# Heads at eight partitions in the distance attention, and normalisations and routing tail of the second loop on GpSimd

## The chip, the cores and the metric

The kernel runs on one core of a Trainium2 chip. The metric is the device time of one execution in microseconds; less is better. A core has TensorE (PE; its weight loads are listed as PEld), VectorE (DVE), ScalarE (ACT), GpSimd (POOL) and SyncE (SP, which issues the DMAs). Each engine works through its own queue in order; engines wait for each other only by semaphores.

## What is computed

The reference is a tower of five blocks over 128 sequences of 128 tokens with 64 joints, cut here to what the change touches:

```
h = tok(x)                                  # three 5-tap convolutions with layer norms, then a projection to 64
h = h + distance_attention(layernorm(h))    # 8 heads of 8, over 64 causal sequences of 256 (here: pairs)
h = h + moe(layernorm(h))                   # top 2 of 8 experts, gelu
h = h + window_attention(layernorm(h))      # 4 heads of 64, window 16, rotary
h = h + routed_mlp(layernorm(h))            # one of 16 experts by sequence, two layers

# distance_attention, for each of the 8 heads
scores = q @ k.T / sqrt(8)                            # masked
p_     = softmax(scores) * mask
dist   = sqrt(clip((p_.sum(-1) - cumsum(p_)) * pos))
scores = scores * clip(exp(dist * -softplus(gamma)))  # masked again
out    = softmax(scores) @ v                          # row 0 set to zero

# moe, for each token
probs = softmax(tokens @ router); w, e = top2(probs); w = w / sum(w)
out = tokens + sum of w_e * (gelu(tokens @ w1[e] + b1[e]) @ w2[e] + b2[e])
```

The inputs are float32.

## The kernel before

The work is cut into 64 pairs of sequences. Two loops run one after the other, each over all pairs: `token_attention_stage` (loop 1, names beginning with ta_) makes the convolutions and the distance attention, `layer_stage` (loop 2, names with ly_) the experts, the window attention and the routed layer. Between them a pair's hidden state stays on the chip in h_all; only the input pairs, one expert's weights for each pair and the results move by DMA inside the loops.

Both loops are software pipelines written by hand. Each engine has one function `body(t, par, live)`: a list of steps in a fixed order, where a step under `live(d)` handles pair t - d. `each_pair` writes out the first bodies (12 in loop 1, 20 in loop 2; the peel), then a hardware loop with four bodies in each round, and then the drain. A body of loop 1 reaches back 8 pairs, one of loop 2 reaches back 12. `after(engine, semaphore, count)` is a wait; `freed` waits until the readers of a shared PSUM bank are done. What stands later in a body of an engine can't start before what stands ahead of it.

Loop 1, the steps that matter here. TensorE: the three convolutions (L693, L702, L733, L754, L764, L784, L798), the projections to V (L771, L773), K (L778) and Q (L794), the mask products that add minus infinity (L806, L808, in bf16 through an identity), the scores (L812), the transposes of the probabilities and the product with V. For K and Q each head has 32 of the 128 partitions of its own, of which 8 carry numbers, in two groups of four heads; so the projections are 256 columns wide for each group, and a score product contracts over 128 partitions. ScalarE copies K into KT for each of the four partition groups (L644), and Q into QT. VectorE: maxima, differences, the scan from the right (L453), the reciprocal and the distance product (L469), the second maximum, the attention output (L490, L493, L497), and the layer norms of the convolutions. GpSimd: the product of the distances with the reciprocals (L357, 512 and 1024 columns), and a copy into h_all (L352).

Loop 2. TensorE: expert layers (L1375 up, L1323 and L1325 down), the combination weights spread over the experts (L1299), the window attention (L1312 projection, L1345 and L1350 product with V, L1368 scores, L1382 output), the routed layer, and transposes. VectorE does everything elementwise: three normalisations (tok at L1098, x at L1105, rx_ at L1131, two instructions each), the routing tail (L1148 to L1176: weights of the two experts, spread over eight columns, and split into three bf16 parts), the Gelu product (L1006), the rotary parts and more. GpSimd has four additions in a body (weff, hAb, hBb, hres). ScalarE has the Gelu, which needs a table load ahead of it and one behind it.

```
def each_pair(eng, depth, body, unroll=2, peel=0):
    for t in range(peel):
        body(t, t % unroll, lambda d, t=t: 0 <= t - d)
    with eng.Fori(peel, PAIRS - unroll + 1, unroll) as i:
        for k in range(unroll):
            body(i + k if k else i, k, lambda d: True)
```

Of the kernel before, what the change touches and what calls it, by code (L numbers as in the profile page):

```python
# [13 lines left out]
BF16 = mybir.dt.bfloat16  # L14
I32 = mybir.dt.int32
ALU = mybir.AluOpType
# [5 lines left out]
HALF = T // 2  # L22
# [119 lines left out]
def token_attention_stage(st, c):  # L142
# [37 lines left out]
    waug = sb("waug", [65, 576])  # L180
# [3 lines left out]
    maskl, maskh = sb("maskl", [128, SL], BF16), sb("maskh", [128, 512], BF16)  # L184
# [7 lines left out]
    QT = sb("QT", [128, 2, 2 * T])  # L192
    KT = sb("KT", [128, 2, 4, 2 * T])
# [49 lines left out]
    with ExitStack() as first:  # L243
        def sb1(n, s, dt=F32):
            return st.sb("ta1_" + n, s, dt, first)

        wraw, lnw, lnb_sel = sb1("wraw", [65, 576]), sb1("lnw", [65, 1]), sb1("lnb_sel", [64, 65])
# [9 lines left out]
                  (cont[:], a["c_cont"].partition_broadcast(128)), (raw[:, 0:512], a["c_maskl"]), (raw[:, 512:1024], a["c_maskh"]),  # L257
                  (rowm[:], a["c_rowm"])]
        with nc.Block() as block:
# [6 lines left out]
            def _(pool):  # L266
# [3 lines left out]
                for k, (buf, v) in enumerate(((xT[64:65], 1.0), (hT[64:65], 1.0), (aT[64:65], 1.0), (KT[:], 0.0), (V9[:], 1.0),  # L270
# [8 lines left out]
            def _(dve):  # L279
                dve.wait_ge(loaded, 16 * len(consts))  # L280
                dve.wait_ge(zeroed, 20)
                n = [0]

                def link(ins):
# [7 lines left out]
                link(dve.tensor_copy(maskh[:], raw[:, 512:1024]))  # L292
# [1263 lines left out]
```

## Time and profile before

| | |
|---|---|
| device time, median of 3 runs | 3285.11 us (3276.07 to 3290.09) |
| time of the profiled execution | 3279.78 us |
| its span, first to last instruction | 3278.0 us |
| mean granted TensorE clock | 0.944 |
| TensorE busy | 3045.7 us (93%) |
| VectorE busy | 2641.6 us (81%) |
| ScalarE busy | 1909.0 us (58%) |
| GpSimd busy | 354.0 us (11%) |

The page of the profile gives the busy time of each engine over the whole span; the two loops have to be read apart. Loop 1 fills the span up to about 2040 us, loop 2 from about 2088 us on. A row of the timeline gives an instruction's start, its duration, engine, line, output and inputs; behind it in brackets stands the idle time of its engine just before, and who ended that. Durations of instructions that follow each other on TensorE overlap, so a step is better read from one start to the next.

### The profile page before, as it was taken

The numbers are of one execution on the slowest core, as the hardware profiler recorded it, in microseconds if no ns is written. First come the engines' busy times: TensorE is split into PE (matmuls) and PEld (weight loads), VectorE is DVE, ScalarE is ACT, GpSimd is POOL, SyncE is SP. The second block draws the span as 40 slices with busy tenths as digits, with TensorE's granted clock in tenths as the row PEclk, the third lists the DMA queues.
The fourth block names the chain that finished last, engine by engine and source line by source line (L and its number), as shares of the span: only waits on it lengthen the run. The fifth ranks groups of instructions, "written<-read, shape, count | busy, mean of one in ns | idle before, by whom it ended". The sixth has DMA issues, their size and how long they took to land. (4 is left out here: it accounts for less than half of the span.)

```text
span 3278.0 us, 69180 instructions
## 1 busy us (share of the span) xinstructions
PE 3045.7 (93%) x23314; PEld 2465.9 (75%) x23378; DVE 2641.6 (81%) x9063; ACT 1909.0 (58%) x4229; POOL 354.0 (11%) x476
## 2 busy tenths in 40 slices
PE   5999999999999999999999997589999999899997
PEld 4788888888788888888888875467777777777775
DVE  3788888888888888888888876389988888888885
ACT  1465655665665565565565565256666666666664
POOL 1011111011011111111111111001111111111110
PEclk9999999999999999999999986589999999999998
DMA  2000000000000000000000000100000000000000
GB/s 83 9 8 8 9 7 8 9 9 6 9 9 6 9 9 6 9 9 6 9 9 6 6 1 0 35 5 11 14 13 11 12 13 11 12 11 12 11 13 17
DMA packets 51660, 37.64 MB, mean 11 GB/s; under 512 B 23430, under 2 KB 50119, under 8 KB 51208
## 3 DMA queue, kind: packets, MB, share of 16 engines
q1 hardware_dynamic: 51336, 33.63, 3.9%
q8 instruction: 166, 2.72, 0.3%
q14 instruction: 158, 1.29, 0.1%
HBM read 29.41 MB, written 4.19 MB: 10 GB/s over the span
## 5 line engine op out<-in xcount | busy, mean ns | idle before, releaser
L357 POOL TENSOR_TENSOR ta_Dd<-ta_Dd,ta_rT 128x512 f32<-128x512 f32 (+1 forms) x128 | 185.3, 1469 | 677.2 <-DVE ta_Dd L469 677.2
L733 PE MATMUL psum<-ta_cin,ta_w 128*128 128x384 f32 x640 | 220.4, 490 | 10.7 <-DVE ta_cin L403 10.2
L453 DVE TENSOR_TENSOR_SCAN ta_R<-ta_cont,ta_E 128x1536 f32<-128x1536 f32 x64 | 214.4, 3350 | 0.3 <-ACT ta_E L605 0.3
L812 PE MATMUL psum<-ta_KT,ta_QT 128*64 128x256 f32 (+1 forms) x1024 | 182.4, 499 | 0.0
L1375 PE MATMUL psum<-ly_tokT,ly_w 128*128 128x256 f32 x512 | 132.9, 405 | 51.7 <-DVE ly_OR L1067 51.7
L754 PE MATMUL psum<-ta_cin,ta_w 128*128 128x256 f32 x640 | 179.4, 435 | 0.0
L733 PEld LDWEIGHTS psum<-ta_cin,ta_w 128*128 128x128 f32 x640 | 116.6, 190 | 82.0 <-issue 12.2
L396 DVE TENSOR_REDUCE ta_mx<-ta_Ss 128x8 f32<-128x512 f32 (+1 forms) x128 | 115.8, 947 | 53.8 <-ACT ta_Ss L565 53.8
L784 PEld LDWEIGHTS psum<-ta_cin,ta_w 128*128 128x128 f32 x1280 | 155.2, 193 | 3.4
L784 PE MATMUL psum<-ta_cin,ta_w 128*128 128x128 f32 x1280 | 155.4, 276 | 0.0
L798 PEld LDWEIGHTS psum<-ta_cin,ta_w 128*128 128x128 f32 x1280 | 153.0, 191 | 3.2
L754 PEld LDWEIGHTS psum<-ta_cin,ta_w 128*128 128x128 f32 x640 | 136.3, 220 | 24.7
L693 PE MATMUL psum<-ta_cin,ta_w 128*128 128x256 f32 x640 | 151.1, 382 | 3.2 <-DVE ta_cin L537 3.2
L798 PE MATMUL psum<-ta_cin,ta_w 128*128 128x128 f32 x1280 | 153.4, 274 | 0.0
L644 ACT ACTIVATE ta_KT<-psum 32x512 f32<-32x512 f32 x256 | 149.4, 584 | 6.5 <-PE psum L778 4.2
L1325 PE MATMUL psum<-ly_w,ly_G 128*128 128x64 f32 x1024 | 151.8, 297 | 0.0
L352 POOL TENSOR_TENSOR h_all<-ta_hcur,ta_unit 128x128 f32 (+1 forms) x64 | 29.0, 454 | 1117.3 <-DVE ta_hcur L414 1117.3
L702 PE MATMUL psum<-ta_cin,ta_w 128*128 128x256 f32 x640 | 149.6, 379 | 0.0
L764 PE MATMUL psum<-ta_cin,ta_w 128*128 128x256 f32 x640 | 149.5, 379 | 0.0
L1375 PEld LDWEIGHTS psum<-ly_tokT,ly_w 128*128 128x128 f32 x512 | 96.5, 198 | 68.5 <-issue 56.3
L1325 PEld LDWEIGHTS psum<-ly_w,ly_G 128*128 128x128 f32 x1024 | 140.8, 213 | 0.0
L1261 ACT ACTIVATE ly_P<-ly_P 128x384 f32<-128x384 f32 x64 | 33.6, 525 | 176.7 <-DVE ly_P L1087 176.7
(293 smaller groups left out, 8202.6 us busy)
## 6 DMA issues: line engine op xcount, KB each, us to landing
ta_xin<-in_x_dram SPq DMA_DIRECT2D x64, 192.0 KB, 2.5
ly_wsel<-in_r_wr_dram SPq DMA_DIRECT2D x64, 129.0 KB, 2.1
out_dram<-ly_fin SPq DMA_DIRECT2D x128, 32.0 KB, 2.0
ta_w<-in_w_dram SPq DMA_DIRECT2D x1, 1280.0 KB
ta_w<-in_w_dram SPq DMA_DIRECT2D x1, 960.0 KB
ta_posg<-in_c_pos_dram SPq DMA_DIRECT2D x1, 768.0 KB
ta_cont<-in_c_cont_dram SPq DMA_DIRECT2D x1, 768.0 KB
ta_w<-in_w_dram SPq DMA_DIRECT2D x1, 640.0 KB
```

Source lines behind the costliest of these rows:

```text
L357: i = pool.tensor_tensor(e, e, spread(rT[:, (par - 4) % 2, 8 * k:8 * k + 8], n), ALU.mult)
L453: dve.tensor_tensor_scan(R[:, 0:SA][:, ::-1], cont[:, ::-1], E1[:, ::-1], 0.0, ALU.mult, ALU.add).then_inc(s["scanned"], 1)
L693: i = pe.matmul(c2, w2[:, kh * 2 + 0], cin2[:, (par - 1) % 2, 0:2, :, kh:kh + J], start=kh == 0, stop=False)
L702: i = pe.matmul(c2, w2[:, kh * 2 + 1], cin2[:, (par - 1) % 2, 1:3, :, kh:kh + J], start=False, stop=kh == 4)
L733: i = pe.matmul(c1, w1[:, kh * 3 + 1], cin1[:, par % 2, 0:3, :, kh:kh + J], start=kh == 0, stop=False)
L754: i = pe.matmul(c1[:, 1:3], w1[:, kh * 3 + 0], cin1[:, par % 2, 0:2, :, kh:kh + J], start=False, stop=False)
L764: i = pe.matmul(c1[:, 0:2], w1[:, kh * 3 + 2], cin1[:, par % 2, 1:3, :, kh:kh + J], start=False, stop=kh == 4)
L784: i = pe.matmul(c3[:, 0], w3[:, kh * 2 + kw, 0:128], cin3[:, (par - 1) % 2, kw, :, kh:kh + J], start=n == 0, stop=n == len(taps2) - 1)
L798: i = pe.matmul(c3[:, 1], w3[:, kh * 2 + kw, 128:256], cin3[:, (par - 1) % 2, kw, :, kh:kh + J], start=n == 0, stop=n == len(taps2) - 1)
L812: i = pe.matmul(S[64 * g:64 * g + 64, base:base + 4 * n], QT[:, f, T * g + HALF * k:T * g + HALF * k + HALF], KT[:, f, :, T * g:T * g + n] ...
L1325: i = pe.matmul(M0[:, 64 * k:64 * k + 64], G[:, (par - 5) % 2, e, n], w2[:, e], start=False, stop=e == NP - 1)
L1375: i = pe.matmul(psum[:, 2 + e // 2, 256 * (e % 2):256 * (e % 2) + 256], w1[:, e], tokT[:, (par - 4) % 2], start=True, stop=True)
```

## The change

**Loop 1.** Head h now lies at partitions 8h to 8h + 7 of a sequence's 64, so Q and K have no gaps: the folded weight matrix shrinks from 576 to 192 columns. Each projection is two products of 128 columns, one for each of the two sequences, which go to the two halves of the output partitions. K is copied eight times by ScalarE, once a head, each time scaled by a column of hm that is one on the head's own partitions and zero elsewhere. A score product contracts over the 64 partitions of its sequence. The masks are added behind the scores and no longer ahead of them, and the mask of the second half is only 64 columns wide a head. The bodies of all engines are written in a new order; ACT of the first convolution falls in the next body, for example, and S is copied at the end of ScalarE's body. Most spacer copies (carry) between statistics and their aggregate are replaced by a wait.

**Loop 2.** The three normalisations and the routing tail go from VectorE to GpSimd. The casts to bf16 become products with a tile of ones. The pipeline reaches back 11 pairs and not 12, the peel is 16 bodies and not 20, and the order of all bodies is new.

```diff
-    QT = sb("QT", [128, 2, 2 * T])
-    KT = sb("KT", [128, 2, 4, 2 * T])
+    QT = sb("QT", [128, T])
+    KT = sb("KT", [128, H0, T])
+    hm = sb("hm", [128, H0])
...
-                    for k in range(2):
-                        i = pe.matmul(S0[:, 256 * k:256 * k + 256], waug[:, 256 + 128 * k:384 + 128 * k], hT[:].rearrange("p g n -> p (g n)"), start=True, stop=True)
+                    for g in range(2):
+                        i = pe.matmul(S0[64 * g:64 * g + 64, 0:T], waug[:, 64:128], hT[:, g], start=True, stop=True)
                     i.then_inc(s["k_done"], 1)
...
-                    for n in range(4):
-                        r = slice(32 * n, 32 * n + 32)
-                        i = act.activation(KT[r, :, n], S0[r, 0:512].rearrange("p (s n) -> p s n", s=2), ACT.Copy)
+                    for h in range(H0):
+                        i = act.activation(KT[:, h], S0[:, 0:T], ACT.Copy, scale=hm[:, h:h + 1])
...
-                    pe.matmul(S0, identb[:], maskl[:], start=True, stop=False, skip_group_check=True)
-                    for b in (S1, S2):
-                        pe.matmul(b, identb[:], maskh[:], start=True, stop=False, skip_group_check=True)
-                    for f in range(2):
-                        for k, base, n in ((0, 4 * HALF * f, HALF), (1, SL + 4 * T * f, T)):
-                            for g in range(2):
-                                i = pe.matmul(S[64 * g:64 * g + 64, base:base + 4 * n], QT[:, f, T * g + HALF * k:T * g + HALF * k + HALF],
-                                              KT[:, f, :, T * g:T * g + n], start=False, stop=True, skip_group_check=True)
+                    counted(pe, s_done_n, ready, s["KT"], s["QT"])
+                    for bank, k, h0, n in ((S0, 0, 0, HALF), (S1, 1, 0, T), (S2, 1, 4, T)):
+                        for g in range(2):
+                            r = slice(64 * g, 64 * g + 64)
+                            pe.matmul(bank[r], QT[r, HALF * k:HALF * k + HALF], KT[r, h0:h0 + 512 // n, 0:n], start=True, stop=False, skip_group_check=True)
+                    pe.matmul(S0, identb[:], maskl[:], start=False, stop=True, skip_group_check=True)
+                    for b in (S1, S2):
+                        i = pe.matmul(b.rearrange("p (h n) -> p h n", h=4)[:, :, HALF:T], identb[:], maskh[:].rearrange("p (h n) -> p h n", h=4), start=False, stop=True, skip_group_check=True)
                     i.then_inc(s["s_done"], 1)
...
+                if live(4):
+                    after(pool, s["w_xt"], t - 4)
+                    counted(pool, w_x_n, ready, s["w_var"], s["w_rstd"])
+                    for k in range(2):
+                        i = pool.tensor_scalar(x[:, k, 0:D], hA[:, (par - 4) % 4][:, k], mv[:, 1, (par - 4) % 2, k, 0:1], rstd[:, 1, (par - 4) % 2, k:k + 1], ALU.subtract, ALU.mult)
+                    i.then_inc(s["w_x"], 1)
...
+                    pool.tensor_tensor(w2, w12[:, (par - 2) % 2, 0], e12[:, (par - 2) % 2], ALU.mult).then_inc(s["m_w2"], 1)
+                    pool.tensor_tensor(e[:, 0], e[:, 0], w12[:, (par - 2) % 2, 0].unsqueeze(2).to_broadcast([128, 2, NEXP]), ALU.mult)
...
+                    pool.tensor_tensor(tok[:, (par - 2) % 4, :, 112:120], tok[:, (par - 2) % 4, :, 104:112], part[:, (par - 2) % 2, 1], ALU.subtract).then_inc(s["m_s2"], 1)
...
-            each_pair(pe, 12, body, 4, 20)
+            each_pair(pe, 11, body, 4, 16)
```

The order on three engines. TensorE in loop 1 from the projections to the scores, before (ta_waug are the folded weights, ta_hT the normalised tokens, ta_cin a convolution's input):

```order
L771 MATMUL psum<-ta_waug,ta_hT 128x64 x2
L773 MATMUL psum<-ta_waug,ta_hT 64x64 x2
L778 MATMUL psum<-ta_hT,ta_waug 128x256 x2
L784 MATMUL psum<-ta_cin,ta_w 128x128 x10
L789 MATMUL psum<-ta_wo,ta_aT 128x64 x2
L794 MATMUL psum<-ta_hT,ta_waug 128x256 x2
L798 MATMUL psum<-ta_cin,ta_w 128x128 x10
L806 MATMUL psum<-ta_maskl,ta_identb 128x512
L808 MATMUL psum<-ta_maskh,ta_identb 128x512 x2
L812 MATMUL psum<-ta_KT,ta_QT 64x256 x2
L812 MATMUL psum<-ta_KT,ta_QT 64x512 x2
```

and the same place now:

```order
L755 MATMUL psum<-ta_hT,ta_waug 64x128 x2
L761 MATMUL psum<-ta_wo,ta_aT 128x64 x2
L766 MATMUL psum<-ta_waug,ta_hT 128x64 x2
L768 MATMUL psum<-ta_waug,ta_hT 64x64 x2
L773 MATMUL psum<-ta_hT,ta_waug 64x128 x2
L779 MATMUL psum<-ident,ta_resn 128x128 x2
L783 MATMUL psum<-ta_cin,ta_w 128x256 x5
L789 MATMUL psum<-ta_woutg,ta_resT 128x64 x2
L82 REGISTER_ALU
L799 MATMUL psum<-ta_KT,ta_QT 64x512 x6
L800 MATMUL psum<-ta_maskl,ta_identb 128x512
L802 MATMUL psum<-ta_maskh,ta_identb 128x4x64 x2
```

K and Q have moved ahead of a convolution, the scores have six products in place of eight, and the masks stand behind them.

VectorE in loop 1 around the distance product (ta_Dd from ta_R and ta_posg), whose end releases GpSimd's long products on ta_Dd; before:

```order
L467 RECIPROCAL ta_rT<-ta_R 128x8 x2
L469 TENSOR_TENSOR ta_Dd<-ta_R,ta_posg 128x1536
L473 BN_STATS ta_ast<-ta_hcur 128x6 x2
L366 COPY ta_scrap<-ident 128x1
L478 BN_AGGR ta_amv<-ta_ast 128x2 x2
L483 TENSOR_REDUCE ta_mx<-ta_Dd 128x8 x2
L490 RECIPROCAL ta_rs<-psum 64x16 x2
L493 TENSOR_TENSOR ta_rs<-ta_rs,ta_rowm 128x16
L497 TENSOR_TENSOR ta_att<-psum,ta_rs 64x2x64 x2
```

and now:

```order
L461 RECIPROCAL ta_rT<-ta_R 128x8 x2
L463 TENSOR_TENSOR ta_Dd<-ta_R,ta_posg 128x1536
L469 TENSOR_SCALAR ta_resn<-ta_y,ta_mv_t,ta_rstd_t 128x128 x2
L477 RECIPROCAL ta_rs<-psum 64x16 x2
L480 TENSOR_TENSOR ta_rs<-ta_rs,ta_rowm 128x16
L484 TENSOR_TENSOR ta_att<-psum,ta_rs 64x2x64 x2
L491 TENSOR_TENSOR h_all<-psum,h_all 128x128
```

The product with ta_rowm has come up to the distance product; statistics and a long maximum stood between them.

GpSimd in loop 2, the whole body before (weff, hAb, hBb, hres), up to the loop's branch:

```order
L977 TENSOR_TENSOR ly_weff<-ly_wsel,ly_ws 128x258
L981 TENSOR_TENSOR ly_hAb<-ly_hA,ly_wbias 128x128
L985 TENSOR_TENSOR ly_hBb<-ly_hB,ly_bo 128x128
L989 TENSOR_TENSOR ly_hres<-ly_hcur,ly_tok 128x128
L56 UNCONDITIONAL_BRANCH
```

and the second half of a body now (ly_x is the window attention's normalised input, ly_w the two experts' weights, ly_eq their columns, ly_tok and ly_part the three parts):

```order
L995 TENSOR_TENSOR ly_weff<-ly_wsel,ly_ws 128x258
L82 REGISTER_ALU
L1000 TENSOR_SCALAR ly_x<-ly_hA,ly_mv,ly_rstd 128x64 x2
L1005 TENSOR_TENSOR ly_hBb<-ly_hB,ly_bo 128x128
L1011 TENSOR_TENSOR ly_w<-ly_w,ly_e 128x2
L1012 TENSOR_TENSOR ly_eq<-ly_eq,ly_w 128x16
L1014 TENSOR_TENSOR ly_eq<-ly_eq,ly_w 128x16
L1016 TENSOR_TENSOR ly_tok<-ly_eq 128x2x8
L1018 TENSOR_TENSOR ly_part<-ly_tok,ly_unit 128x16
L1020 TENSOR_TENSOR ly_tok<-ly_tok,ly_part 128x2x8
L1022 TENSOR_TENSOR ly_part<-ly_tok,ly_unit 128x16
L1024 TENSOR_TENSOR ly_tok<-ly_tok,ly_part 128x2x8
```

The tail closes GpSimd's body; TensorE's transpose of its result (m_wt) is the third step of TensorE's next body.

## Rows read from the trace of the kernel before

**Rows 1.** Stretches: length, then PE, PEld, DVE, ACT, POOL busy; clock, DMA.

```profile
700.00:1000.00 300.00, 296.42 (x2125) 243.09 (x2128) 251.98 (x668) 177.27 (x360) 33.49 (x30) 0.98 0.03 8
...
2600.00:2800.00 200.00, 181.44 (x1636) 146.56 (x1637) 172.04 (x811) 126.93 (x320) 22.14 (x44) 0.94 0.05 11
```

**Rows 2.** One line each, ns min/median/max, first and last start: scan, loop 2's copy.

```profile
L453 DVE TENSOR_TENSOR_SCAN ta_R<-ta_cont,ta_E x64: 3344/3350/3357, 120.9 to 2013.2; 128x1536 f32<-128x1536 f32 x64
...
L1000 DVE COPY ly_hcur<-h_all x64: 193/207/228, 2087.9 to 3126.2; 128x128 f32 x44, 128x128 f32<-128x128 f32 x20
```

**Rows 3.** Timeline of VectorE in loop 2, the opening copy: start, duration [idle before].

```profile
2644.11 0.23 DVE L1000 COPY ly_hcur<-h_all 128x128 f32 x1 [2.60 <-issue]
...
2662.89 0.21 DVE L1000 COPY ly_hcur<-h_all 128x128 f32 x1
...
2696.10 0.21 DVE L1000 COPY ly_hcur<-h_all 128x128 f32 x1
...
2715.44 0.23 DVE L1000 COPY ly_hcur<-h_all 128x128 f32 x1 [2.60 <-issue]
```

**Rows 4.** Timeline of TensorE in loop 2, a plain pair and the next jump.

```profile
2701.23 0.67 PE L1345 MATMUL psum<-ly_PT,ly_qkv 64*64 64x128 f32 x16
...
2702.50 1.13 PE L1368 MATMUL psum<-ly_KT,ly_QT 64*64 64x48 f32 x32
2704.75 1.97 PE L1375 MATMUL psum<-ly_tokT,ly_w 128*128 128x256 f32 x8 [1.12 <-DVE ly_OR L1067]
2706.55 1.89 PE L1382 MATMUL psum<-ly_mw,ly_OR 128*128 128x64 f32 x16
...
2716.96 0.43 PE L1323 MATMUL psum<-ly_b,ly_tokT 128*128 128x64 f32 x2 [2.40 <-DVE ly_G L1006]
```

**Rows 5.** Timeline of VectorE in loop 1, the first step behind a jump.

```profile
947.34 0.62 DVE L372 BATCH_NORM_STATS2 ta_stats_t<-ta_xin 128x6 f32<-128x192 f32 x2 [2.67 <-issue]
```

**Rows 6.** Timeline of TensorE in loop 1: masks, scores, K, a convolution.

```profile
1003.32 0.59 PE L808 MATMUL psum<-ta_maskh,ta_identb 128*128 128x512 bf16 x2
1003.84 2.80 PE L812 MATMUL psum<-ta_KT,ta_QT 128*64 128x256 f32 x16
...
1026.10 1.13 PE L778 MATMUL psum<-ta_hT,ta_waug 65*128 65x256 f32 x4
1027.07 2.40 PE L784 MATMUL psum<-ta_cin,ta_w 128*128 128x128 f32 x20
```

**Rows 7.** Timeline of ScalarE in loop 1: one copy of 128 columns.

```profile
1026.21 0.28 ACT L629 ACTIVATE ta_V<-psum 128x128 f32<-128x128 f32 x1 [2.56 <-PE psum L773]
```

**Rows 8.** Groups of GpSimd by shape: count, busy us, mean ns, idle before.

```profile
L357 POOL TENSOR_TENSOR ta_Dd<-ta_Dd,ta_rT 128x1024 f32<-128x1024 f32 x64 | 121.3, 1895 | 0.0
...
L989 POOL TENSOR_TENSOR ly_hres<-ly_hcur,ly_tok 128x128 f32<-128x128 f32 x64 | 29.3, 458 | 39.6 <-DVE ly_tok L1098 39.6
```

**Rows 9.** Two VectorE lines with two SBUF inputs: ns min/median/max.

```profile
L493 DVE TENSOR_TENSOR ta_rs<-ta_rs,ta_rowm x64: 176/239/822, 206.5 to 2061.2; 128x16 f32<-128x16 f32 x64
...
L1164 DVE TENSOR_TENSOR ly_tok<-ly_eq x64: 174/429/436, 2096.3 to 3191.0; 128x16 f32<-128x16 f32 x64
```

**Rows 10.** Timeline of GpSimd in loop 2.

```profile
2710.60 0.46 POOL L985 TENSOR_TENSOR ly_hBb<-ly_hB,ly_bo 128x128 f32<-128x128 f32 x1 [9.50 <-DVE ly_fin L1154]
```

**Rows 11.** Timeline of VectorE in loop 2: a normalisation; the tail's start, and what follows it.

```profile
2706.86 0.53 DVE L1098 TENSOR_SCALAR ly_tok<-ly_hcur,ly_mv,ly_rstd 128x64 f32<-128x64 f32 x2
...
2710.37 0.25 DVE L1159 TENSOR_TENSOR ly_eq<-ly_eq,ly_w 128x16 f32<-128x16 f32 x2
...
2712.11 0.24 DVE L1180 MAX8 ly_m<-ly_lg 128x8 f32<-128x8 f32 x2
```

**Rows 12.** Timeline of ScalarE in loop 2: Gelu's first table load, and what follows.

```profile
2706.79 1.28 ACT L1265 ACT_TABLE_LOAD   x1
...
2710.48 0.47 ACT L1271 ACTIVATE ly_H<-psum,ly_weff 128x256 f32<-128x256 f32 x1
...
2711.91 0.59 ACT L1199 ACTIVATE ly_PT<-psum 128x512 f32<-128x512 f32 x1
```

More of the change, by code:

```diff
@@ new lines, in body @@
+                if live(2):
+                    after(dve, s["h_tok"], t - 1)
+                    for k in range(2):
+                        i = dve.bn_stats(ast[:, k], hcur[:, (par - 2) % 2, k])
+                    i.then_inc(s["stats4"], 1)
+                    dve.wait_ge(ready, 1)
+                    after(dve, s["stats4"], t - 1)
+                    for k in range(2):
+                        i = dve.bn_aggr(amv[:, (par - 2) % 2, k], ast[:, k])
+                    i.then_inc(s["var4"], 1)
@@ L989, in body @@
                     pool.tensor_tensor(hres[:, (par - 1) % 4], hcur[:, (par - 1) % 2], tok[:, (par - 1) % 4, :, 0:D], ALU.add).then_inc(s["m_res"], 1)
-            each_pair(pool, 10, body, 4, 20)
+                if live(6):
+                    after(pool, s["m_h"], t - 5)
+                    after(pool, s["w_h"], t - 9)
+                    pool.tensor_tensor(hAb[:, (par - 6) % 4], hA[:, (par - 6) % 4], wbias[:].unsqueeze(1).to_broadcast([128, 2, D]), ALU.add).then_inc(s["w_b"], 1)
+                if live(0):
+                    after(pool, s["m_wt"], t - 3)
+                    counted(pool, m_x_n, ready, s["m_var"], s["m_rstd"])
+                    for k in range(2):
+                        i = pool.tensor_scalar(tok[:, par, k, 0:D], hcur[:, par % 2][:, k], mv[:, 0, par % 2, k, 0:1], rstd[:, 0, par % 2, k:k + 1], ALU.subtract, ALU.mult)
+                    i.then_inc(s["m_x"], 1)
@@ new lines, in body @@
+                if live(9):
+                    after(pool, s["r_xt"], t - 9)
+                    counted(pool, r_x_n, ready, s["r_var"], s["r_rstd"])
+                    for k in range(2):
+                        i = pool.tensor_scalar(rx_[:, k, 0:D], hB[:, (par - 9) % 4][:, k], mv[:, 2, (par - 9) % 2, k, 0:1], rstd[:, 2, (par - 9) % 2, k:k + 1], ALU.subtract, ALU.mult)
+                    i.then_inc(s["r_x"], 1)
+                if live(9):
+                    after(pool, s["r_H3"], t - 10)
+                    after(pool, s["r_l2"], t - 10)
+                    after(pool, w_loaded[(par - 9) % 2], loads(t - 9, (par - 9) % 2))
+                    pool.tensor_tensor(weff[:, (par - 9) % 2], wsel[:, (par - 9) % 2], ws[:], ALU.add).then_inc(s["r_weff"], 1)
@@ new lines, in body @@
+                if live(1):
+                    after(dve, s["m_lg"], t)
+                    dve.tensor_copy(lg[:, (par - 1) % 2].rearrange("p k e -> p (k e)"), M0[:, 0:16]).then_inc(s["m_lgc"], 1)
+                if live(11):
+                    after(dve, s["r_out"], t - 10)
+                    after(dve, s["r_b"], t - 10)
+                    if not isinstance(t, int) or t - 11 >= 4:
+                        after(dve, stored[(par - 11) % 4], (t - 11 - (par - 11) % 4) * 8)
+                    dve.tensor_tensor(fin[:, (par - 11) % 4], M1[:, 0:128].rearrange("p (s d) -> p s d", s=2), hBb[:, (par - 11) % 4], ALU.add).then_inc(s["r_fin"], 1)
```

1205 lines of the change are left out of this document (572 added, 633 removed).

## The prediction

> **What bounds the kernel now.** I read the table of stretches first, then the two lines that mark one pair each, and then one pair of each loop engine by engine. In loop 1 TensorE is busy for 296.42 of 300 us and VectorE for 251.98; in loop 2 the figures are 181.44 and 172.04 of 200, at a granted clock of 0.94 [rows 1]. The scan runs once a pair: 64 starts from 120.9 to 2013.2 make a step of 1892.3 / 63 = 30.04 us. The copy that opens loop 2 starts 64 times from 2087.9 to 3126.2 [rows 2]. So in loop 1 TensorE works 0.988 x 30.04 = 29.68 us of each step, VectorE 25.2: TensorE is the bound, and only what shortens it shortens the loop.
>
> Loop 2 has no single bound. Its plain step is 16.6 us (2662.89 to 2696.10 is two) [rows 3]. TensorE idles in it for 1.12 us until VectorE has made ly_OR [rows 4], so its own work is about 15.5. Four steps, 2644.11 to 2715.44, take 71.33 us and not 66.4: once in four pairs the loop jumps back and VectorE stands still for 2.60 us [rows 3], then TensorE waits 2.40 us for ly_G [rows 4]. That jump costs 4.9 us. Loop 1 has it too (2.67 us on VectorE) [rows 5], and hides nearly all of it in VectorE's spare 4.8 us a step.
>
> **Loop 1, TensorE.** The K projection is now four instructions, L778, and the next line starts 0.97 us after it (1026.10 to 1027.07) [rows 6]; Q has the same shape. After the change each is two products of 128 columns, one in each column half, again four instructions. L784's twenty instructions of 128 columns take 2.40 us, 0.12 each [rows 6]. So a projection costs 0.48 one after another. L812 shows what two column halves save: its sixteen instructions (eight of 256, eight of 512 columns) would cost 5.76 at that rate and take 2.80 [rows 6]. A projection then lies between 0.24 and 0.48; I take 0.40, nearer the upper end, as a run of four instructions overlaps less than one of sixteen. Saved: 2 x 0.57 = 1.14 us (0.98 to 1.46). The mask products shrink from 1536 to 1024 columns; two of 512 take 0.59 [rows 6], so 0.25 goes (0.2 to 0.3).
>
> The scores stream as many columns as before: twelve instructions of 512 in place of eight of 256 and eight of 512. What changes is that the two groups now lie in different row halves of the array. Without any overlap they cost 12 x 0.48 = 5.76, with the overlap of today 2.88. Loop 2 has both forms. L1345 (64 x 64, sixteen of 128 columns, 1.92 at the same rate) takes 0.67, but its row halves write different banks. L1368 has the halves of the new scores, in one bank: 32 of 48 columns, 1.44 at that rate, take 1.13 with the last one's tail [rows 4]. So the overlap is there, and its depth is not shown; I take 2.9, since the long streams here lose less at their ends than 48 columns do, and keep 2.8 to 5.76. TensorE's work: 29.68 - 1.14 - 0.25 + 0.1 = 28.4 us.
>
> **Loop 1, the others.** ScalarE now makes eight masked copies of 128 columns where it made four of 512. One such copy takes 0.28 [rows 7], so at most 2.2 us; ScalarE is busy for 177.27 of 300 [rows 1] and hides it. Gone, that cover would cost up to 2.2 us a pair, because the scores follow at once. VectorE's work stays at 25.2, but its order is new. Right behind the product that releases GpSimd (the distance, L469) now stand the normalisation of the conv result, two reciprocals and the product with ta_rowm (L493), with the attention output, the sum into h_all and the second maximum queued behind it. GpSimd meanwhile runs its 512 and then its 1024 columns (1.895 us for the latter) [rows 8]. L493 already shows what that does: 176 ns at best, 239 in the middle, 822 at worst [rows 9]. It may now wait for nearly the whole long product; bounds 0 and 1.9, I take 1.5, because VectorE gets there before the long product is half done. VectorE then needs 25.2 + 1.5 + 2.67 / 4 = 27.4 of TensorE's 28.4. One microsecond of slack, where 4.8 were, doesn't cover its waits for S, for the conv output and for the exponential; I add the 0.36 that TensorE idles today (30.04 - 29.68) and 0.35 more: a step of 29.1 (28.7 to 29.9). Gain: 0.94 x 63 = 59 us.
>
> The Trainium skill, page "SBUF - State Buffer", section "SBUF: two separate sides", says that VectorE with two SBUF inputs, or in a two-port mode, and GpSimd hold one port pair as an exclusive lock, the later one blocking until the earlier instruction ends; it speaks against this change. The trace agrees with it: L1164, with two SBUF inputs, takes 174 ns at best and 429 in the middle [rows 9], and in this pair GpSimd's hBb runs at that place [rows 10]. By the rule to the letter L493 would wait the full 1.9, and loop 1 would gain some 25 us less.
>
> **Loop 2.** VectorE loses three pairs of normalisations (a pair takes 0.53 [rows 11], some 0.45 where the next instruction overlaps it, so 1.4) and the routing tail, 2710.37 to 2712.11 [rows 11], together 3.1 us of the step. It then no longer bounds a plain step. GpSimd gets them. Its products of 128 columns take 458 ns, of 1024 columns 1895 [rows 8]: 1.6 ns a column and 0.25 us for the instruction. A normalisation of 64 columns is then 0.35, a tail operation of 2 to 16 columns 0.25, and 0.3 with its wait for the one ahead (between 0.17, VectorE's best for the same [rows 9], and 0.5, the 128 columns and a wait). The place decides: the tail is last in GpSimd's body, behind the normalisation for the window attention, which waits for ScalarE, which waits for Gelu; and TensorE's next body waits for the tail as its third step (m_wt), with the whole body queued behind. I follow that ring: m_up 1.97 [rows 4]; Gelu with its two table loads, 2706.79 to 2710.48, 3.69, then ten small ScalarE instructions at 0.29 (five in the 1.43 us to 2711.91) [rows 12], 2.9; two normalisations 0.7; hBb 0.46 [rows 10]; eight tail operations 2.4; m_wt and m_cb, two and four instructions, about 1.0 at 0.12 to 0.24; w_out 1.89 [rows 4]. Sum 15.0, and six hand-overs at 0.07 (L1375's end, 2706.72, to the load at 2706.79) make 15.4, a hair under TensorE's own 15.5. Collisions with VectorE's two-input products come on top: 429 - 174 = 0.25 each [rows 9], two to four in the ring, 0.7. So 16.1 (15.5 to 17.7). Over some 53 full pairs: 0.5 x 53 = 27 us. The peel shrinks from 20 to 16 pairs, so there are 12 jumps for 11: 4.9 us lost. The pipeline is one pair shallower: after the last copy come 3278.0 - 3126.2 = 152 us for 12 drain steps, so 12.6 us gained. Together 35 us.
>
> **Set-up.** One large memset goes and the constants shrink, beside loads that end later; nothing. Of the moved steps none issues a DMA except the weight load on SP, which moves forward by one pair with its reader; its queue holds only the stores, and nobody waited there.
>
> **The sum.** The profiled execution took 3279.78 us, 5 under the median of the three runs. 3279.8 - 59 - 35 = 3186, and 5 to stand beside the median: **3190**. From the bounds: loop 1 gains 9 to 84, loop 2 loses up to 50 or gains up to 66.
>
> **The rivals.**
> *The whole gain.* The collisions fall beside other work, and TensorE bounds both loops: 28.7 and 15.5 us. Gains 84 and 58 + 8: 3135. For it: TensorE at 0.988 in loop 1. Against it: VectorE's thin slack and L1164.
> *VectorE takes over loop 1.* Step 29.8; gains 15 and 35: 3235. For it: 27.4 of 28.4 before any wait.
> *The GpSimd tail takes over loop 2.* At 0.5 an operation it takes 4.0, the step 17.7, and loop 2 loses 58 - 8: 3276, no change. For it: the dependent chain of eight. Against it: the small constant of an instruction [rows 8].
> *Slower: the new scores don't overlap.* Two row halves that write one bank would go one after the other: 5.76 in place of 2.8, TensorE 31.3, the step 31.6, loop 1 loses 99: 3349. It makes the kernel slower by over 0.5% from scores of about 5.0 us. Against it: L1368 overlaps in just that form. The Trainium skill, page "TensorEngine Tiling (Array Packing)", section "Restrictions and Gotchas", says that different row tiles cannot access the same PSUM bank at the same time; L1368's 1.13 us against 1.44 doesn't bear that out.
> *The change doesn't do what it says:* the heads' products are as long as before, only masked by zeros; that is in the sum already.
>
> **How the numbers follow.** Chances: my forecast 0.52, the whole gain 0.18, the GpSimd tail 0.13, VectorE in loop 1 0.10, the scores 0.07. The range takes in the first, the second with its bounds, and VectorE's case, and part of the tail's: 3110 to 3265; outside are most of the tail's, the scores and the low edge, about 0.2. 0.5%, 16 us, is about what a measurement of this kernel can tell from no change. Faster by more: 0.52 + 0.18 + 0.10 and a little of the tail's, 0.83; within: 0.08, from the tail's; slower: 0.07 and the tail's upper end, 0.09.
>
> **What would show it.** Each projection under 0.5 us and the scores near 2.9; a scan step of 29.1, TensorE idling about 0.7 us of it; the product with ta_rowm at over 1 us; in loop 2 a plain step near 16.1, VectorE with idle time, tail operations at 0.25 to 0.3, and TensorE waiting for GpSimd's last tail operation at m_wt. Scores over 5 us, or tail operations over 0.5, would make the forecast wrong; a scan step at 30 would show that VectorE took TensorE's place.

## The result, and the profile after

The changed kernel takes 3096.91 us (median of 4 runs, 3094.99 to 3100.97), beside 3280.59 for the kernel before: a ratio of 0.944, 95% interval 0.941 to 0.947. The forecast was 3190 with a range of 3110 to 3265: faster, as said, but by twice as much, and below the range. In the profiled executions the span fell from 3278.0 to 3099.1 us, by 178.9.

The same views as in [rows 1, 2, 9], of the changed kernel. First the stretches (length; PE, PEld, DVE, ACT, POOL busy; clock; DMA):

```profile
700.00:1000.00 300.00, 297.40 (x2209) 237.57 (x2217) 273.10 (x639) 181.59 (x419) 33.45 (x30) 0.99 0.03 8
...
2600.00:2800.00 200.00, 191.73 (x1783) 159.16 (x1783) 155.35 (x717) 139.73 (x349) 100.44 (x219) 0.94 0.06 12
```

Then one line each (ns min/median/max, first and last start): the scan, the blocked product with ta_rowm, loop 2's opening copy.

```profile
L405 DVE TENSOR_TENSOR_SCAN ta_R<-ta_cont,ta_E x64: 3350/3357/3359, 103.9 to 1927.4; 128x1536 f32<-128x1536 f32 x64
...
L480 DVE TENSOR_TENSOR ta_rs<-ta_rs,ta_rowm x64: 174/1332/1812, 192.8 to 1974.2; 128x16 f32<-128x16 f32 x64
...
L1036 DVE COPY ly_hcur<-h_all x64: 196/236/285, 2002.0 to 2969.2; 128x128 f32 x48, 128x128 f32<-128x128 f32 x16
```

With [rows 2] these marks cut the 178.9 us into pieces. The first scan comes 17.0 us earlier (103.9 for 120.9). The 63 scan steps take 1823.5 us for 1892.3: 28.94 a step for 30.04, 68.8 us. From the last scan to the first copy nothing changes (74.6 and 74.7). The 63 copy steps take 967.2 for 1038.3: 71.1 us. Behind the last copy stand 129.9 us for 151.8: 21.9. The forecast had 0, 59, 0, 22 (27 for the plain steps less 5 for a jump) and 12.6. So loop 1 was nearly right, and most of what is missing, 49 us, lies in loop 2's steps.

Two stretches of TensorE in loop 2 (start, duration, line [idle before]): a plain pair, then the pair behind the loop's jump.

```profile
2615.84 1.95 PE L1331 MATMUL psum<-ly_tokT,ly_w 128*128 128x256 f32 x8
...
2620.72 0.38 PE L1355 MATMUL psum<-ident,ly_rx_ 128*128 128x128 f32 x2
2620.94 0.60 PE L1362 MATMUL psum<-ident,ly_qkv 128*128 128x128 f32 x4
...
2622.39 0.70 PE L1373 MATMUL psum<-ly_rxT,ly_wi 64*128 64x256 f32 x2 [0.27 <-ACT ly_rxT L1244]
...
2659.18 0.44 PE L1311 MATMUL psum<-ident,ly_tok 128*128 128x128 f32 x2
2661.39 0.61 PE L1318 MATMUL psum<-ly_tokb,ly_selb 128*128 128x256 bf16 x4 [1.77 <-DVE ly_OR L1042]
...
2663.57 3.63 PE L1331 MATMUL psum<-ly_tokT,ly_w 128*128 128x256 f32 x8
```

A plain pair takes 15.26 us (copies at 2611.76, 2627.03, 2642.28), where 16.1 were forecast. TensorE waits in it once, 0.27 us, for ScalarE's ly_rxT (a copy that the routed layer's product L1373 reads). Behind the jump it waits 1.77 us for ly_OR, and then m_up (L1331) takes 3.63 us where it took 1.95. The stretch of just that row shows why (columns as above):

```profile
2663.70:2666.90 3.20, 3.20 (x9) 2.58 (x9) 3.20 (x14) 2.59 (x6) 2.29 (x3) 0.50 0.00 0
```

The granted clock is 0.50, the lower of its two levels (1.2 GHz). So this jump is paid twice. Of the eleven jumps back two show m_up at 1.95; there the two steps behind the jump cost 2.0 and 2.3 us more than two plain ones, at the other nine 3.3 to 6.3 us.

VectorE makes ly_OR late because its copy ahead of it starts late:

```profile
2659.71 0.23 DVE L1036 COPY ly_hcur<-h_all 128x128 f32 x1 [2.08 <-POOL ly_hres L974]
```

The profile names GpSimd's ly_hres as what ended this wait. But in plain pairs the copy starts 1.0 us ahead of that ly_hres (2642.28 and 2643.29) and doesn't wait; what held VectorE is shown under the place of the code, below.

GpSimd in the same pair: the last normalisation, and the first and last operation of the routing tail.

```profile
2639.48 1.14 POOL L1000 TENSOR_SCALAR ly_x<-ly_hA,ly_mv,ly_rstd 128x64 f32<-128x64 f32 x2 [1.71 <-ACT ly_rstd L1266]
...
2640.99 0.20 POOL L1011 TENSOR_TENSOR ly_w<-ly_w,ly_e 128x2 f32<-128x2 f32 x1
...
2643.11 0.22 POOL L1024 TENSOR_TENSOR ly_tok<-ly_tok,ly_part 128x16 f32<-128x16 f32 x1
```

The tail takes 2.34 us (2640.99 to 2643.33; forecast 2.4), a normalisation 0.57 (forecast 0.35). The tail's end is no wait for TensorE: m_wt starts behind its own queue, 0.58 us later.

### The profile page after: what moved, and what is told of

The parts are those of the page before. It is cut to its first block and busy times, and to the rows that moved or that the text cites. A ratio compares the mean times of both kernels' runs of the same rounds, so it can differ in the third digit from the quotient of the medians.

```text
span 3099.1 us, 69268 instructions
## 1 busy us (share of the span) xinstructions
PE 2917.6 (94%) x23056; PEld 2343.6 (76%) x23120; DVE 2531.7 (82%) x7846; ACT 1875.5 (61%) x4485; POOL 739.4 (24%) x1372
## 5 line engine op out<-in xcount | busy, mean ns | idle before, releaser
L636 ACT ACTIVATE ta_KT<-psum,ta_hm 128x128 f32<-128x128 f32 x512 | 138.9, 382 | 145.9 <-PE psum L755 145.9
L665 ACT ACTIVATE ta_Ss<-psum 128x1536 f32<-128x1536 f32 x64 | 92.8, 1450 | 185.7 <-PE psum L802 185.7
L808 PEld LDWEIGHTS psum<-ta_cin,ta_w 128*128 128x128 f32 x640 | 116.4, 190 | 98.1 <-DVE ta_cin L513 26.4
L799 PE MATMUL psum<-ta_KT,ta_QT 64*64 64x512 f32 x768 | 182.6, 609 | 0.8 <-ACT ta_QT L654 0.8
L402 DVE SCALAR_TENSOR_TENSOR ta_Dd<-ta_Dd,ta_Ss 128x1536 f32<-128x1536 f32 x64 | 112.5, 1758 | 75.4 <-ACT ta_Dd L577 75.4
L750 PE MATMUL psum<-ta_cin,ta_w 128*128 128x256 f32 x640 | 165.9, 410 | 3.6 <-DVE ta_cin L443 3.6
L1331 PE MATMUL psum<-ly_tokT,ly_w 128*128 128x256 f32 x512 | 147.3, 438 | 6.6 <-DVE ly_G L1059 5.9
L727 PEld LDWEIGHTS psum<-ta_cin,ta_w 128*128 128x128 f32 x1280 | 147.7, 190 | 4.3
L710 PEld LDWEIGHTS psum<-ta_cin,ta_w 128*128 128x128 f32 x1280 | 150.0, 193 | 0.3 <-DVE ta_cin L397 0.2
L783 PE MATMUL psum<-ta_cin,ta_w 128*128 128x256 f32 x640 | 149.8, 379 | 0.0
L682 PE MATMUL psum<-ta_cin,ta_w 128*128 128x256 f32 x640 | 149.5, 379 | 0.0
L697 PE MATMUL psum<-ta_cin,ta_w 128*128 128x256 f32 x640 | 149.4, 379 | 0.0
L750 PEld LDWEIGHTS psum<-ta_cin,ta_w 128*128 128x128 f32 x640 | 126.0, 205 | 23.5 <-DVE ta_cin L443 4.8
L1325 PE MATMUL psum<-ly_mw,ly_OR 128*128 128x64 f32 x1024 | 136.3, 292 | 4.6 <-DVE ly_OR L1042 4.6
L1325 PEld LDWEIGHTS psum<-ly_mw,ly_OR 128*128 128x128 f32 x1024 | 133.8, 211 | 6.6 <-DVE ly_OR L1042 5.7
L983 POOL TENSOR_SCALAR ly_tok<-ly_hcur,ly_mv,ly_rstd 128x64 f32<-128x64 f32 x128 | 79.0, 627 | 246.2 <-ACT ly_rstd L1216 246.2
```

Of the source, the lines that this page charges most:

```text
L682: i = pe.matmul(c1[:, 1:3], w1[:, kh * 3 + 0], cin1[:, (par - 1) % 2, 0:2, :, kh:kh + J], start=False, stop=False)
L697: i = pe.matmul(c1[:, 0:2], w1[:, kh * 3 + 2], cin1[:, (par - 1) % 2, 1:3, :, kh:kh + J], start=False, stop=kh == 4)
L710: i = pe.matmul(c3[:, 0], w3[:, kh * 2 + kw, 0:128], cin3[:, (par - 2) % 2, kw, :, kh:kh + J], start=n == 0, stop=n == len(taps2) - 1)
L727: i = pe.matmul(c3[:, 1], w3[:, kh * 2 + kw, 128:256], cin3[:, (par - 2) % 2, kw, :, kh:kh + J], start=n == 0, stop=n == len(taps2) - 1)
L750: i = pe.matmul(c2, w2[:, kh * 2 + 0], cin2[:, (par - 1) % 2, 0:2, :, kh:kh + J], start=kh == 0, stop=False)
L783: i = pe.matmul(c2, w2[:, kh * 2 + 1], cin2[:, (par - 1) % 2, 1:3, :, kh:kh + J], start=False, stop=kh == 4)
```

## The experiments

Every ratio is to the kernel before, with its 95% interval. "Placing" means one-column copies on VectorE in a set-up, while it waits for loads: nothing changes but where its later code lies.

**One loop at a time.** The changed loop 1 with the old loop 2, and the reverse; each loop with its own constants.

> The changed loop 1 with loop 2 of before. Theory A (the two loops add up as the places of the scan and of the copy say): of the span, 17.0 us went before the first scan and 68.8 over the 63 scan steps, so 3280.6 - 86 = 3195 us, scan step 28.94, copy step 16.5. Rival B (loop 1 gained little by itself, and what the changed kernel shows there comes from something both loops share, such as the granted clock, 0.952 for 0.944): above 3230.

> Loop 1 of before with the changed loop 2. Theory A: 71.1 us over the 63 copy steps and 21.9 after the last copy, 3280.6 - 93 = 3188 us, copy step 15.35. Rival B (the prediction's size for loop 2, with the rest from elsewhere): 3280.6 - 35 = 3245.

Measured: 3190.19 (0.973, 0.970 to 0.976) and 3187.71 us (0.972, 0.970 to 0.975). A in both: 92 and 94 us below the kernel before, 3282.06 in the runs beside these. The loops add up, and the start and the drain belong to their loops.

**Loop 2's parts taken back.** In the changed kernel, the normalisations go to VectorE again, and then the tail alone:

```
e5:  - pool.tensor_scalar(tok | rx_ | x ...)   + dve.tensor_scalar(...) behind w_sum; x ahead of the maximum
e6:  - pool: eight operations of the tail      + dve: the same eight, last in the body
```

> The changed kernel with its three pairs of normalisations of loop 2 on VectorE again, in the same order otherwise; the routing tail stays on GpSimd. Theory A (TensorE bounds the plain step; VectorE has idle time of 0.60, 0.71 and 0.52 us in front of hA, fin and the maximum, and 1.4 us more work falls mostly into it): step 15.3 to 15.6, 3097 to 3118 us. Rival B (VectorE's work lies on the ring, so that what it is relieved of is the gain): 53 x 1.4 = 74 us more, 3171.

> The changed kernel with the routing tail on VectorE again, as the last of its body, and the normalisations on GpSimd. Theory A (what counts is the stretch from the scores' end over VectorE to the product with ly_OR): VectorE takes 2.93 us there today, from 2625.79 to 2628.72, and TensorE needs ly_OR at 2629.37; with 1.74 us more it comes 1.1 us too late in each plain step, 53 x 1.1 = 58 us, 3155 us, TensorE waiting for ly_OR. Rival B (the tail hides in VectorE's idle time): 3097 to 3110. Rival C (all of it on the ring): 3189.

Measured: 3096.95 us (0.944, 0.941 to 0.948) and 3276.40 (0.998, 0.996 to 1.001). The normalisations on GpSimd are worth nothing: 1.4 us of VectorE's work went into its idle time. Taking the tail back costs 179 us, all of loop 2's gain and more. TensorE with the tail on VectorE, a plain pair:

```profile
2652.73 0.44 PE L1311 MATMUL psum<-ident,ly_tok 128*128 128x128 f32 x2
2654.38 0.60 PE L1318 MATMUL psum<-ly_tokb,ly_selb 128*128 128x256 bf16 x4 [1.21 <-DVE ly_OR L1023]
2654.82 1.90 PE L1325 MATMUL psum<-ly_mw,ly_OR 128*128 128x64 f32 x16
2656.55 3.63 PE L1331 MATMUL psum<-ly_tokT,ly_w 128*128 128x256 f32 x8
```

and the stretch:

```profile
2600.00:2800.00 200.00, 178.48 (x1485) 146.71 (x1484) 139.72 (x675) 118.17 (x292) 62.44 (x103) 0.85 0.05 10
```

A named the wait (1.1 us forecast, 1.21 there) and missed what follows it: m_up at 3.63 us. Of the 33 pairs read between 2250 and 2950 us, 32 have it at 2.9 to 3.73. The granted clock is 0.85, the copy step 18.2 us for 15.35. Only one place for the tail in VectorE's new body was tried, the last, ahead of the next body's copy and ly_OR.

**The tail alone, in the old order.** The kernel before, with only the tail on GpSimd: ahead of hBb and ly_hres (e10), then behind ly_hres (e12).

```
e10:  pool: weff, hAb, + tail, hBb, hres        dve: - tail
e12:  pool: weff, hAb, hres, + tail, hBb        dve: - tail
```

> The kernel before with the routing tail alone moved to GpSimd, ahead of hBb in its body; the order, the depth and the normalisations as before. Theory A (in the kernel before VectorE filled the plain step, 16.6 us with 0.5 idle, and the tail's 1.7 to 2.0 us are what it had to lose): the step falls to 15.0 to 15.6, 52 to 83 us, 3198 to 3228 us. Rival B (the gain comes from the new order of loop 2, and the tail alone puts a wait for GpSimd in VectorE's place): 3260 or more.

> As e10_tail_only (the kernel before with the routing tail alone on GpSimd), but with GpSimd's ly_hres ahead of the tail, since in e10_tail_only VectorE's opening copy waited 2.34 us a pair for ly_hres, which stood behind the tail and hBb. Theory A (the tail is enough where nothing waits behind it): the step falls from 16.0 over all pairs to 15.0 to 15.5, 3195 to 3228 us. Rival B (the old order of TensorE and VectorE itself costs more than the tail: TensorE still waits 0.99 us for ly_OR): 3245 or more.

Measured: 3250.92 us (0.989, 0.986 to 0.992) and 3251.93 (0.989, 0.987 to 0.991). B in the second; e10 lies between A's 3228 and B's 3260. In e10 VectorE's copy waits for GpSimd:

```profile
2575.21 0.23 DVE L1027 COPY ly_hcur<-h_all 128x128 f32 x1 [2.34 <-POOL ly_hres L1016]
```

In e12 that wait is gone, and others have its place, on VectorE

```profile
2570.68 1.28 DVE L1033 TENSOR_TENSOR ly_G<-ly_G,psum 128x512 f32<-128x512 f32 x2 [1.53 <-PE psum L1301]
...
2574.16 0.95 DVE L1058 TENSOR_REDUCE ly_ms<-ly_sq 128x12 f32<-128x768 f32 x1 [0.98 <-ACT ly_sq L1215]
```

and on TensorE, which still waits for VectorE:

```profile
2562.80 1.96 PE L1377 MATMUL psum<-ly_tokT,ly_w 128*128 128x256 f32 x8 [1.12 <-DVE ly_OR L1094]
```

TensorE waits for ly_OR and VectorE, one product later, for TensorE: as these waits read, a ring through both takes 16.7 us in the old order, though VectorE is spared the tail. The plain step is 16.70 us (16.92 in e10), no better than before. The some 30 us that both gained came from the jumps: the two steps behind one mostly take 16.9 to 17.1 us, where they took 19.4 and 18.8. VectorE no longer stands still there, and the second instruction queue, explained below, shows no packet from 2450 to 3100 us in either. So it takes both, the tail on GpSimd and the new order, to reach 15.26.

**Two probes of the plain step.** Two more products of 128 columns ahead of GpSimd's tail, and ScalarE's ly_rxT ahead of its two neighbours:

```
e3:  + for k in range(2): pool.tensor_tensor(pad[:, k], bo, wbias, ALU.add)     ahead of the tail
e4:  act:  + rxT                                                                behind Gelu's table load
           H3, H2, - rxT, QT
```

> The changed kernel with two more products of 128 columns on GpSimd (0.46 us each by the rows of hres) right ahead of the routing tail of each pair; their result is not used. Theory A (GpSimd's ring doesn't bind the plain step: its tail ends 0.58 us before TensorE wants it): 0.92 - 0.58 = 0.34 us a plain step, 53 x 0.34 = 18 us, 3115 us, TensorE waiting for the tail in front of the transposes of ly_tok. Rival B (the prediction's ring through GpSimd sets the step): 53 x 0.92 = 49, 3146 us.

> The changed kernel with ScalarE's copy ly_rxT ahead of the two ly_H activations behind Gelu. Theory A (in a plain step TensorE's only idle time is 0.27 us for ly_rxT, so ScalarE's block behind Gelu is what ends last): the copy ends 0.9 us earlier, the step falls to TensorE's own 15.0, 53 x 0.27 = 14 us, 3083 us. Rival B (another step of ScalarE or VectorE comes last in its place): 3097 within 5 us.

Measured: 3123.86 us (0.951, 0.949 to 0.952) and 3095.18 (0.943, 0.941 to 0.945). In e3 the plain step is 15.70, 0.44 longer where A had 0.34 and B 0.92, and TensorE waits for the tail:

```profile
2646.02 0.44 PE L1315 MATMUL psum<-ident,ly_tok 128*128 128x128 f32 x2 [0.38 <-POOL ly_tok L1028]
```

So the ring through GpSimd is some 0.5 us short of binding. In e4 the plain step falls to 14.95 as A said; the time of the whole can't be told from the changed kernel's, as the two steps behind a jump cost 5.1 us more than two plain ones, 4.2 in the changed kernel (means of eleven); e15, below, shows the gain.

**The jump.** Eight pairs a round in place of four (e7), and VectorE's ly_OR ahead of the jump (e13):

```
e7:   - each_pair(eng, depth, body, 4, 16)     + each_pair(eng, depth, body, 8, 16)
e13:  dve:  - if live(8): OR ...   second in the body     + if live(7): OR ...   last in the body
```

> The changed kernel with eight pairs in a round of loop 2 in place of four, so 6 jumps for 12. Theory A (a jump costs 64.34 - 4 x 15.26 = 3.3 us, once a round whatever its length): 6 x 3.3 = 20 us, 3077 us. Rival B (the cost grows with the code of a round): 3097.

> The changed kernel with VectorE's ly_OR as the last of its body of the pair before in place of the second of its body, so that it stands ahead of the loop's jump and not behind it. Theory A (at the jump VectorE's queue stands still, ly_OR comes late, TensorE waits 1.77 us for it and then runs the next products at the lower clock, m_up 3.46 us in place of 1.78): with ly_G, which has 2.0 us of slack, behind the jump, a jump costs 0.5 to 1 us in place of 3.3 to 4.6, 12 x 3.4 = 41 us, 3056 us. Rival B (the jump holds up every engine, so the wait only changes its place): 3085 to 3100.

Measured: 3100.64 us (0.943, 0.942 to 0.945) and 3077.65 (0.937, 0.935 to 0.939). B in e7: half the jumps, each about twice as dear. TensorE now stands still itself, in the second pair of a round:

```profile
2718.71 0.99 PE L1292 MATMUL psum<-ly_PT,ly_qkv 64*64 64x128 f32 x16 [3.43 <-issue]
```

e13 gains half of what A said and lies between A and B. ly_OR is in time, but ly_G, which had 2.0 us of slack, is not:

```profile
2653.92 3.49 PE L1331 MATMUL psum<-ly_tokT,ly_w 128*128 128x256 f32 x8 [1.41 <-DVE ly_G L1051]
```

**Loop 1: the score order and the blocked product.**

```
e9:  - for bank ...: for g in range(2): matmul        + for g in range(2): for bank ...: matmul
e8:  - dve.tensor_tensor(rs[:], rs[:], rowm[:], ALU.mult)
```

> The changed kernel with the twelve score products of loop 1 written so that the six of one row half stand first and the six of the other behind them, in place of in turns. Theory A (the two row halves overlap only when products of both stand in turns): 12 x 0.48 = 5.76 us for 2.79, the step 3.0 us longer, 63 x 3.0 = 187 us, 3284 us. Rival B (the halves of one product's passes overlap whatever the order): 3097.

> The changed kernel without loop 1's product of ta_rs with ta_rowm (the mask of the first row is left out of the attention output), which takes 1.33 us in the middle, blocked while GpSimd runs its long product. Theory A (TensorE bounds loop 1, 28.69 of the step's 28.94 us, and VectorE waits 1.27 us a step for the exponential anyway): at most 0.25 us a step, 3081 to 3097 us. Rival B (the blocked 1.3 us is on the ring): 63 x 1.1 = 69 us less, 3028.

Measured: 3149.96 us (0.958, 0.957 to 0.960) and 3053.63 (0.930, 0.928 to 0.932). The scores, in turns in the changed kernel and then one half after the other:

```profile
1012.28 2.79 PE L799 MATMUL psum<-ta_KT,ta_QT 64*64 64x512 f32 x12
```

```profile
1008.51 3.70 PE L799 MATMUL psum<-ta_KT,ta_QT 64*64 64x512 f32 x12
```

The order costs 0.85 us a step (29.79), 53 us in all, not the 3 that A had: the halves overlap in part even so, as the second one's first product starts 0.91 us behind the first one's (1009.42 and 1008.51). Even in this order the scores stay far below the 5.76 us of the prediction's rival.

e8 was a surprise. Its scan step is 28.90 us, beside 28.94: the blocked product costs loop 1 next to nothing. Nearly all of the 43 us lie in loop 2, which was not edited: each step of its rounds takes 15.25 to 15.34, at the jump too. The rows of the DMA queues (packets, MB, share) differ in one. The changed kernel:

```profile
q14 instruction: 99, 0.81, 0.1%
```

and e8_no_rs:

```profile
q14 instruction: 44, 0.36, 0.0%
```

55 packets are 5 for each of the 11 jumps back, and they stand at the jumps: at the one shown above three start from 2656.5 to 2660.1 us, around the late copy at 2659.71, then one each at 2672 and 2697. From 2300 to 2900 us the changed kernel shows 46 of them, e8 none. In the compiled program VectorE's loop 2 has 331 instructions; e8 has 16 instructions fewer ahead of it.

**Is it the place of the code?** Four kernels to tell:

```
e14, e15 (with e4's edit):  loop 2's set-up   + for k in range(80): dve.tensor_copy(place[:, k:k + 1], ident[:, 0:1])
e16 (with e8's edit):       loop 2's set-up   + the same, range(16)
e17 (the kernel before):    loop 1's set-up   + the same, range(80)
```

> The changed kernel with 80 one-column copies on VectorE in loop 2's set-up, while it waits for loads there (19.36 us idle); nothing else differs, so VectorE's loop 2 (331 instructions in the program) lies 80 instructions later. Theory A (VectorE's stall at the jump is the loading of its own code, and whether it happens hangs on where the loop lies): no stall, every step 15.26 to 15.34 as in e8_no_rs, 55 packets fewer on the second instruction queue (99 to about 45), 3097 - 43 = 3054 us. Rival B (e8_no_rs gained by the product that it left out): 3097.

> e8_no_rs (the product of ta_rs with ta_rowm left out of loop 1) with 16 one-column copies on VectorE in loop 2's set-up, which puts its loop 2 back where the changed kernel has it. Theory A (place): the stall is back, about 99 packets on the second instruction queue, 3097 us within 8. Rival B (the product): 3054.

> e14_place together with e4_rxt_first. Theory A of both: every step of loop 2 at 14.95 us, 60 x 0.31 = 18 us below e14_place, 3035 us. Rival (the two gains overlap, as the jump rounds hid the shorter ring): 3054.

> The kernel before with 80 one-column copies on VectorE in loop 1's set-up, so that its loop 1 lies 80 instructions later; its loop 2, 389 instructions long, is as long as before. Theory A (loop 1's stall of 2.67 us on VectorE at each jump goes too): the second instruction queue falls from 158 packets by some 60; loop 1's step falls from 30.04 to between 29.7 and 30.0, since TensorE idles 0.36 us a step at most: 3258 to 3281 us. Rival B (the stall stays): 158 packets, 3281.

Measured: e14 3055.18 us (0.930, 0.928 to 0.932), e16 3099.87 (0.944, 0.942 to 0.946), e15 3038.43 (0.925, 0.923 to 0.927), e17 3286.91 (1.001, 0.999 to 1.003). A in the first three. In e17 the packets fell as A said and the time did not: 3286.91 is above A's 3281, no different from before, and its scan step is 30.16. The changed kernel with nothing but 80 copies in its set-up:

```profile
q14 instruction: 45, 0.37, 0.0%
```

and loop 2 of that kernel:

```profile
2600.00:2800.00 200.00, 196.03 (x1961) 163.34 (x1960) 167.47 (x772) 150.32 (x378) 108.81 (x237) 1.00 0.06 14
```

The clock is 1.00, no step of the rounds is longer than 15.34, and 42 us are gone: 3.8 us for each of 11 jumps (the rounds alone gain 46 us, 4.2 each; the pairs behind the last copy take 4.0 us longer). e16, with the product still left out but the loop back at its old place, shows 99 packets and the changed kernel's time. e17 loses the stall in loop 1 of the kernel before (158 packets fall to 98) and gains nothing; VectorE had 4.8 us of slack a step there. The changed kernel's loop 1 is without it as it stands: the queue has no packet from 400 to 1800 us, where the kernel before has 58. The runs that edit the changed kernel and are read for other causes (e3 to e6, e9, e13) show 99 or 100 packets as it does, so the stall is in all of them. e15, with both causes mended, is the fastest kernel of the study; TensorE is busy for 199 of 200 us:

```profile
2600.00:2800.00 200.00, 199.31 (x1966) 166.39 (x1965) 170.97 (x794) 152.75 (x387) 109.65 (x238) 1.00 0.06 13
```

## Why the prediction was right and wrong

**Loop 1: right, with two errors that cancelled.** The forecast was a step of 29.1, measured 28.94. K takes 0.37 us (0.40 forecast). Q now runs in turns with V: both take 1.13 where V alone took 0.86, so Q adds 0.27 (0.40). The scores take 2.79 (2.9). TensorE's busy time is still 0.991 x 28.94 = 28.69 us, above the 28.4 of the sum; by starts, some 0.2 us of that stands in transposes and small products that the change only moved. On the other side the sum had TensorE idle for 0.71 us of a step, 0.35 of it added for VectorE's waits on account of the blocked product; it idles 0.25. VectorE's stall at the jump, 2.67 / 4 in its sum, is gone too. The product is blocked as forecast, 1.33 us in the middle (1.5): in one pair it ends at 1009.51, 0.04 us behind GpSimd's long product.

```profile
1006.54 2.93 POOL L351 TENSOR_TENSOR ta_Dd<-ta_Dd,ta_rT 128x512 f32<-128x512 f32 x2 [25.51 <-DVE ta_Dd L463]
...
1008.18 1.33 DVE L480 TENSOR_TENSOR ta_rs<-ta_rs,ta_rowm 128x16 f32<-128x16 f32 x1
```

The Trainium skill, page "SBUF - State Buffer", section "SBUF: two separate sides", says that a VectorE operation with two SBUF inputs and a GpSimd operation lock each other out of a shared port pair; the trace agrees with it. But e8 with e14 shows the price of the block: 0.04 us a step. The Trainium skill, page "TensorEngine Tiling (Array Packing)", section "Restrictions and Gotchas", says that different row tiles cannot access the same PSUM bank at the same time. For this form the measurement differs: products of the two halves start 0.01 us apart and write one bank (other partitions of it), and the twelve take 2.79 us, 3.70 when one half is written behind the other.

**Loop 2: the step that failed.** The prediction took the larger of a ring through GpSimd (15.4) and TensorE's own work (15.5) and put 0.7 us of collisions on top: 16.1, where 15.26 was measured. All three terms were off.
- *TensorE's own work* was read as the step less the marked idle time, 16.6 - 1.12. The marked idle time is too small where short groups queue. In the kernel before, for example, the two transposes of ly_rx_ (L1412, start 2693.40) were followed after 0.55 us by the next group, which marks only 0.16 as idle; in the changed kernel the same two (L1355) are followed after 0.22 (2620.72 to 2620.94). e15 shows the true figure: 14.95 with TensorE at 0.997.
- *The ring through GpSimd* is some 14.8 (15.70 - 0.92 in e3), not 15.4; the hand-overs were counted too dear, and m_wt waits behind its own queue.
- *The collisions* happen (L1138's eight products take 1.45 us in the middle, 1.04 before) but fall on VectorE, which waits for TensorE 0.5 to 0.7 us at three places of a pair. A cost that lands on an engine with idle time is no term of the step. In e5 the same eight products take 1.83 us in the middle, and the plain step stays at 15.26.

What did bind beside TensorE's own work, ScalarE's block behind Gelu (e4), was in the ring that the prediction followed, but it binds through ly_rxT for the routed layer and not through the tail. 0.84 us a plain step over 53 pairs is 45 of the 49 us missing in loop 2's steps.

**Loop 2: relief was not the reason.** The prediction counted what VectorE loses, 3.1 us, and took it that VectorE then no longer bounds the plain step. e5, e10 and e12 show that the amount is not what counts: the normalisations' half is worth nothing, and the tail's half nothing in the plain step without the new order. What counts is how much VectorE has to do between the scores' end and ly_OR: 2.9 us in the changed kernel, 4.4 in e6.

**The jump.** 4.9 us each was taken over as a constant. It is 3.8 to 4.2 in the changed kernel, about half of it the lower clock where that falls (2.0 and 2.3 us where it doesn't), and zero in e14. "12 jumps for 11" counts rounds: by the copy steps VectorE jumps back ten times before and eleven times now. In place of a loss of 5 us the long steps, less a plain one each, fell from some 54 to some 46 us.

**Start and drain.** 17.0 and 21.9 us against 0 and 12.6. e1 and e2 show to which loop they belong; which of the moved steps shortens the start was not tried.

**The rivals.** "The whole gain", 3135, had the right reason (collisions beside other work, TensorE the bound) in loop 2, with 15.5 us for TensorE where it is 15.0. VectorE in loop 1, the GpSimd tail and the scores did not come: the tail is some 0.5 us a step short of binding (e3), and the scores take 3.70 us even in the worse order (e9).

## What to carry to other kernels

Find a step's true floor from the starts of neighbouring groups, not from the step less its marked idle time; and put a cost into the sum only on the engine whose wait ends last. Here moving work off a full engine paid only with an order that let the others come earlier: take the part back alone, and put it alone into the old order, before saying which of the two gained. Look at the instruction queues' packets: if they grow with the number of jumps, a few dozen harmless instructions in a set-up are worth a try; here they gave 42 us, where the change gave 184.

## What was not expected of the hardware

**A loop's jump can be free or cost 3.8 us, by the place of the code.** VectorE's loop 2 stalled where its 331 instructions lay at 2208 to 2539 of its program (the changed kernel, e16), and not at 2192 to 2523 (e8) or 2288 to 2619 (e14). With each stalled jump came 5 packets of some 8.2 KB (0.81 MB in 99). The Trainium skill, page "Runtime: NRT & Kernel Launch", section "Instruction fetch mechanics", says that a taken branch to code outside the engine's small window of instruction memory has to wait until that code is fetched by DMA. The packets agree with it. Where the boundary lies that decides was not settled.

**A wait can cost more than its length, and the length doesn't tell.** Behind waits of 1.21, 1.41 and 1.77 us m_up took 3.49 to 3.63 us (e6, e13, the changed kernel). But behind a longer wait in the changed kernel it did not:

```profile
2466.70 0.61 PE L1318 MATMUL psum<-ly_tokb,ly_selb 128*128 128x256 bf16 x4 [2.02 <-DVE ly_OR L1042]
...
2468.88 1.95 PE L1331 MATMUL psum<-ly_tokT,ly_w 128*128 128x256 f32 x8
```

In e12, waits of 1.36 us were followed once by 3.65 us and else by 1.97, and the kernel before, with waits of 0.98 to 1.37 us in its plain pairs, kept 1.97 throughout. In e6 the granted clock of a whole stretch fell to 0.85, and the step, jumps included, rose from 15.35 us to 18.2. What decides when the clock falls was not settled.
